# The second product's features as two halves apart, in an adjacency kernel with two layers

## The chip, the core and the metric

The kernel runs on one core of one Trainium2 chip. The metric is device time in microseconds for one execution: the median of the runs shown.

## The reference

x is 4096 x 256 (f32), adj is 4096 x 4096 with values 0 and 1. Two layers follow each other, each a residual and a layer norm over 256 features:

```
hidden = x @ W0 + b;   A = (adj != 0);   deg = column sums of A
x1 = layernorm(x + (A @ hidden) / deg)

mx    = x1 @ W1                       (mobius_matvec: scaled rows of mx, with |x1| and |mx|)
gamma = max(2 / (1 - |XW|^2), 1e-15)
denom = adj @ (gamma - 1);  nom = adj @ (gamma * XW);  alpha = row sums of adj
out   = layernorm(x1 + expmap0(relu(logmap0(mobius_scalar_mul(alpha, midpoint(nom / denom))))))
```

The two products with the 4096 x 4096 matrix (A @ hidden, and adj @ [gamma * XW, gamma - 1, 1]) are nearly all of the arithmetic.

## The kernel before

Rows are cut into T = 32 tiles of P = 128, four tiles to a block (C = 4, Q = 8 blocks). adj is read twice, in CHUNKS = 64 chunks of 512 x 512 each time, by SP's queue into raw; each chunk of the first pass becomes marks (VectorE, mark, L572) and then ring (ScalarE, convert, L293), in the second pass raw goes to ring at once (L293). ring holds three chunks in the type f32r; four f32r column tiles of a chunk are the weights of TensorE.

Features are held as a high part (rounded to f32r) and a low part (the rest), and both are multiplied, so that the sum keeps its precision. In the **first product** (chunk0, L430) one matmul has 512 moving columns: 256 high and 256 low features of one tile, which lie T * F elements apart, and writes 512 columns of a bank. In the **second product** (chunk1, L455 and L457; for the last two blocks chunk1_by_tile, L476 and L477) each weight tile is used by two matmuls: the low part with four extra columns (G = 260: gamma - 1 in high and low, a one for the row sum, a zero), and the high part (256), both added into columns 0 to 259 of the same bank. Each is one run of consecutive elements. A chunk is 16 matmuls in the first product and 32 in the second.

Between the products each of the last eight chunks of the first product has transposes (L486) and dense products (L496, plain f32) between its groups of matmuls. VectorE computes weights of the tiles (weigh, L668), GpSimd writes the high tiles (high_features, L232 to L237), VectorE the low ones (low_features, L692 to L707). They are written into feats, over the first product's features, so both functions wait on chunk_done until TensorE is through with what they overwrite. TensorE starts chunk q of the second product's first block after feats_ready q + 1 (L445).

ScalarE evicts a finished tile of the second product in store_sums (L334 to L340) as one ACTIVATE of 260 columns, which counts up sums_stored; VectorE's tail (midpoint, L777) reads the features and the extra columns from it. Every engine's program is written out by hand in the order in which it runs, with semaphores between the engines.

## Time and profile before

| | |
|---|---|
| median of 3 runs | 562.08 us |
| the runs | 562.08, 567.55, 558.94 us |
| the profiled execution | 561.52 us |
| its span, first to last instruction | 559.7 us |
| mean granted TensorE clock | 0.990 |
| TensorE, VectorE, ScalarE, GpSimd busy | 542.8, 365.1, 352.6, 104.2 us |

Busy time is the sum over instructions of the time they were at work; for TensorE matmuls overlap, so the time from one start to the next is shorter than the duration shown. L numbers are lines of the kernel before; in the changed kernel the same statements stand a few lines lower.

### The profile page before, as it was taken

Reading aid. Unit: us, or ns where it says so; the run is one execution under the profiler, and the core shown is the slowest. Engines: PE = TensorE matmul, PEld = TensorE weight load, DVE = VectorE, ACT = ScalarE, POOL = GpSimd, SP = SyncE. Lnnn points to the kernel's source line nnn. Section 1 sums busy time; section 2 is a strip of 40 time slices with the busy share of each in tenths; the row PEclk is TensorE's granted clock in tenths of the full one; section 3 lists DMA queues with packets and bytes.
Section 4 is the critical chain, followed back from the end, with each engine's and each line's share of the span. In section 5 each row is a group of like instructions: output and inputs, shape, how many; then the busy total and the mean of one; then the engine's idle time right before and its main releaser. Section 6 shows DMA issues by size and latency. Waiting matters only on the chain.

```text
span 559.7 us, 9431 instructions
## 1 busy us (share of the span) xinstructions
PE 542.8 (97%) x3406; PEld 492.7 (88%) x3406; DVE 365.1 (65%) x1465; ACT 352.6 (63%) x417; POOL 104.2 (19%) x112
## 2 busy tenths in 40 slices
PE   9999999999999999999999999999999999999990
PEld 7888787888888888888888999999999999999990
DVE  2898887867795949899778850056204564376566
ACT  3655555565655555677786784586556767598752
POOL 4740000000000000022397530031003020021111
PEclk9999999999999999999999999999999999999995
DMA  7979899989986777800015578768777786868780
GB/s 302 397 280 383 321 367 376 343 339 376 367 350 277 317 284 283 318 2 0 1 46 196 213 274 268 286 227 324 281 292 261 279 294 248 288 236 294 262 310 19
DMA packets 22862, 148.06 MB, mean 265 GB/s; under 512 B 2464, under 2 KB 3104, under 8 KB 6432
## 3 DMA queue, kind: packets, MB, share of 16 engines
q1 hardware_dynamic: 22528, 147.07, 70.1%
q8 instruction: 27, 0.44, 0.3%
q10 hardware_dynamic: 288, 0.39, 0.3%
q14 instruction: 19, 0.16, 0.1%
HBM read 143.26 MB, written 4.19 MB: 263 GB/s over the span
## 4 chain that ended last, share of the span: by engine, by line
PE 70%; DVE 15%; DMA 8%; POOL 3%; issue 2%; ACT 0%; POOLq 0%; DVEq 0%; ACTq 0%
PE banks L430 21%; PE banks L455 16%; PE banks L457 16%; DMA raw<-in_adj_cols_dram 8%; DVE marks L572 6%; PE banks L476 5%; PE banks L477 5%; PE banks L414 5%; DVE nodes L599 2%; POOL feats L236 2%; DVE stats L592 2%; DVE nodes L620 2%; POOL mx_norm L222 1%; PE banks L496 1%; PE banks L514 1%
## 5 line engine op out<-in xcount | busy, mean ns | idle before, releaser
L430 PE MATMUL banks<-feats,ring 128*128 128x512 f32 x1024 | 242.0, 394 | 1.6 <-DVE nodes L582 1.6
L430 PEld LDWEIGHTS banks<-feats,ring 128*128 128x128 f32 x1024 | 191.1, 188 | 41.0 <-issue 2.4
L455 PE MATMUL banks<-feats,ring 128*128 128x260 f32 x768 | 182.8, 284 | 0.7 <-DVE nodes L582 0.7
L457 PE MATMUL banks<-feats,ring 128*128 128x256 f32 x768 | 182.1, 279 | 0.0
L293 ACT ACTIVATE ring<-marks 128x2048 fp32r<-128x2048 uint8 x64 | 122.6, 1916 | 85.6 <-PE banks L430 83.9
L572 DVE TENSOR_SCALAR_CACHE_REDUCE marks<-raw 128x512 uint8<-128x512 f32 x256 | 159.6, 682 | 23.9 <-DMA raw<-in_adj_cols_dram 23.4
L293 ACT ACTIVATE ring<-raw 128x2048 fp32r<-128x2048 f32 x64 | 121.5, 1909 | 60.9 <-PE banks L457 54.3
L457 PEld LDWEIGHTS banks<-feats,ring 128*128 128x128 f32 x768 | 145.8, 190 | 0.1
L455 PEld LDWEIGHTS banks<-feats,ring 128*128 128x128 f32 x768 | 144.2, 188 | 1.3 <-DVE nodes L582 0.9
L768 DVE SCALAR_TENSOR_TENSOR x1T_sb<-wide 128x256 f32<-128x256 f32 x32 | 13.5, 422 | 77.0 <-ACT wide L340 76.8
L476 PE MATMUL banks<-feats,ring 128*128 128x260 f32 x256 | 60.6, 283 | 0.0
L477 PE MATMUL banks<-feats,ring 128*128 128x256 f32 x256 | 60.6, 279 | 0.0
L222 POOL TENSOR_TENSOR roots<-spread,exponents 128x8 f32<-128x8 f32 x8 | 13.2, 1644 | 228.2 <-DVEq L551 228.2
L477 PEld LDWEIGHTS banks<-feats,ring 128*128 128x128 f32 x256 | 48.6, 190 | 0.0
L476 PEld LDWEIGHTS banks<-feats,ring 128*128 128x128 f32 x256 | 48.1, 188 | 0.0
L222 POOL TENSOR_TENSOR triple_roots<-triple,halves 128x4 f32<-128x4 f32 (+3 forms) x16 | 21.0, 1328 | 133.2 <-DVEq L551 133.2
L236 POOL TENSOR_SCALAR feats<-wide,scale 128x256 fp32r<-128x256 f32 x32 | 31.1, 989 | 6.3 <-DVEq L690 6.3
L414 PE MATMUL banks<-w_sb,wide 128*128 128x256 f32 x128 | 28.6, 385 | 0.1
L271 ACT ACT_TABLE_LOAD x21 | 26.9, 1283 | 2.0 <-PEq L923 1.6
L414 PEld LDWEIGHTS banks<-w_sb,wide 128*128 128x128 f32 x128 | 24.5, 193 | 4.0 <-DMA wide<-in_x_cols_dram 0.3
L213 POOL TENSOR_TENSOR feats<-nodes,feats 128x256 fp32r<-128x256 f32 x32 | 22.5, 731 | 11.1 <-ACT feats L282 10.9
L582 DVE TENSOR_TENSOR nodes<-banks,nodes 128x256 f32<-128x256 f32 x32 | 12.3, 420 | 17.6 <-ACT nodes L305 16.9
(123 smaller groups left out, 419.6 us busy)
## 6 DMA issues: line engine op xcount, KB each, us to landing
raw<-in_adj_cols_dram SPq DMA_DIRECT2D x112, 1024.0 KB, 5.3
raw<-in_adj_tail_dram SPq DMA_DIRECT2D x16, 1024.0 KB, 6.3
wide<-in_x_dram SPq DMA_DIRECT2D x4, 1024.0 KB, 8.8
wide<-in_x_cols_dram SPq DMA_DIRECT2D x7, 512.0 KB, 12.3
out_dram<-nodes SPq DMA_DIRECT2D x7, 512.0 KB, 9.2
wide<-in_x_cols_dram SPq DMA_DIRECT2D x2, 256.0 KB, 4.3
w_sb<-in_w_dram ACTq DMA_DIRECT2D x1, 256.0 KB, 3.8
w_sb<-in_w_dram SPq DMA_DIRECT2D x1, 256.0 KB, 5.4
```

The costliest lines, as they stand in the source:

```text
L213: pool.tensor_tensor(both[:, 1, t, :], hid[:, t % HIDS, :], both[:, 0, t, :].bitcast(F32), ALU.subtract).then_inc(split_done, 1)
L222: pool.tensor_tensor(dst, src, exponent, ALU.pow).then_inc(pow_done, 1)
L236: pool.tensor_scalar(high[:, t, :], mx[:, t, :], one["scale"][:, t:t + 1], None, ALU.mult)\
L271: act.activation(one["warm"][:, 1:2], one["warm"][:, 0:1], which).then_inc(warmed, 1)
L293: act.activation(ring[:, n % RING, :, :], src, ACT.Copy).then_inc(ring_ready, 1)
L414: last = pe.matmul(banks[:, t % BANKS, 0:F], xT[:, q, c, k, :], w0_sb[:, k, :], start=(k == 0), stop=(k == KT - 1))
L430: last = pe.matmul(acc[:, i, :].rearrange("p (s f) -> p s f", s=2), ring[:, n % RING, c, i * P:(i + 1) * P], both[:, :, C * q + c, :], sta ...
L455: pe.matmul(acc[:, i, 0:G], columns, low[:, t, 0:G], start=(t == 0), stop=False)
L457: last = pe.matmul(acc[:, i, 0:F], columns, high[:, t, :], start=False, stop=(t == T - 1))
L476: pe.matmul(acc[:, i, 0:G], columns, low[:, t, 0:G], start=(t == 0), stop=False)
L477: last = pe.matmul(acc[:, i, 0:F], columns, high[:, t, :], start=False, stop=(t == T - 1))
L572: last = dve.tensor_scalar(marks[:, n % BYTES, c, :], raw[:, n % RAW, c, :], 0.0, None, ALU.not_equal, ALU.add, accum_out=deg_parts[:, C * ...
```

## The change

high becomes two halves of 128 features, the second half T * 128 elements behind the first; low becomes two halves of 128 features and two extra columns each, at a pitch of HW = 136 elements a tile (before: 272 for 260), the second half T * HW behind the first. The extra columns are gamma - 1 (high) and the one behind the first half, gamma - 1 (low) and the zero behind the second. A low matmul reads two runs of 130 and still writes one run of 260. A high matmul reads two runs of 128 and writes columns 0 to 127 and 130 to 257. store_sums puts the columns back into the old order of sums with two ACTIVATEs. The waits of high_features and low_features on chunk_done are set for the new places.

```diff
--- before.py
+++ after.py
@@ -20,7 +20,8 @@
 BANKS = 8
 KT = F // P
 G = F + 4
-LW = F + 16
+H = F // 2
+HW = H + 8
 
 F32 = mybir.dt.float32
 F32R = mybir.dt.float32r
@@ -56,7 +57,7 @@
         def sem(name):
             return ctx.enter_context(nc.semaphore(name))
 
-        feats = sb("feats", [P, T * (F + LW)], F32R)
+        feats = sb("feats", [P, T * F + 2 * T * HW], F32R)
         nodes = sb("nodes", [P, T, F])
         wide = sb("wide", [P, T * G])
         ring = sb("ring", [P, RING, C, W], F32R)
@@ -89,8 +90,9 @@
         sums = wide[:, :].rearrange("p (t g) -> p t g", t=T)
         hid = nodes[:, T - HIDS:T, :]
         both = feats[:, 0:2 * T * F].rearrange("p (s t f) -> p s t f", s=2, t=T)
-        high = feats[:, 0:T * F].rearrange("p (t f) -> p t f", t=T)
-        low = feats[:, T * F:].rearrange("p (t g) -> p t g", t=T)
+        high = feats[:, 0:T * F].rearrange("p (s t f) -> p s t f", s=2, t=T)
+        low = feats[:, T * F:].rearrange("p (s t g) -> p s t g", s=2, t=T)
+        halves_of = "p (s f) -> p s f"
 
         banks = ctx.enter_context(nc.psum_tensor("banks", [P, BANKS, 512], F32))
         acc = banks[:, 0:C, :]
@@ -231,9 +233,10 @@
 
             def high_features(q, weights):
                 pool.wait_ge(scale_ready, weights)
-                pool.wait_ge(chunk_done, CHUNKS - Q + q + 1)
+                pool.wait_ge(chunk_done, CHUNKS - Q + Q // 2 + q // 2 + 1)
                 for t in range(C * q, C * (q + 1)):
-                    pool.tensor_scalar(high[:, t, :], mx[:, t, :], one["scale"][:, t:t + 1], None, ALU.mult)\
+                    pool.tensor_scalar(high[:, :, t, :], mx[:, t, :].rearrange(halves_of, s=2),
+                                       one["scale"][:, t:t + 1], None, ALU.mult)\
                         .then_inc(hi1_done, 1)
 
             pool.wait_ge(const_ready, 3)
@@ -337,7 +340,10 @@
                     wait_tile(Q + b, c)
                 else:
                     act.wait_ge(chunk_done, CHUNKS + end_of_tile(t) + 1)
-                act.activation(sums[:, t, :], acc[:, c, 0:G], ACT.Copy).then_inc(sums_stored, 1)
+                evicted = acc[:, c, 0:G].rearrange(halves_of, s=2)
+                act.activation(sums[:, t, F:G].rearrange(halves_of, s=2), evicted[:, :, H:H + 2], ACT.Copy)
+                act.activation(sums[:, t, 0:F].rearrange(halves_of, s=2), evicted[:, :, 0:H], ACT.Copy)\
+                    .then_inc(sums_stored, 1)
 
             def rectify(g):
                 act.wait_ge(signs_ready, g + 1)
@@ -452,9 +458,9 @@
                     for c in range(C):
                         t = C * q + c
                         columns = ring[:, n % RING, c, i * P:(i + 1) * P]
-                        pe.matmul(acc[:, i, 0:G], columns, low[:, t, 0:G],
+                        pe.matmul(acc[:, i, 0:G], columns, low[:, :, t, 0:H + 2],
                                   start=(t == 0), stop=False)
-                        last = pe.matmul(acc[:, i, 0:F], columns, high[:, t, :],
+                        last = pe.matmul(acc[:, i, 0:G].rearrange(halves_of, s=2)[:, :, 0:H], columns, high[:, :, t, :],
                                          start=False, stop=(t == T - 1))
                     if i == C - 1:
                         last.then_inc(chunk_done, 1)
@@ -473,8 +479,9 @@
                 for k in range(K):
                     t = K * half + k
                     columns = by_tile[:, k * P:(k + 1) * P]
-                    pe.matmul(acc[:, i, 0:G], columns, low[:, t, 0:G], start=(t == 0), stop=False)
-                    last = pe.matmul(acc[:, i, 0:F], columns, high[:, t, :], start=False, stop=(t == T - 1))
+                    pe.matmul(acc[:, i, 0:G], columns, low[:, :, t, 0:H + 2], start=(t == 0), stop=False)
+                    last = pe.matmul(acc[:, i, 0:G].rearrange(halves_of, s=2)[:, :, 0:H], columns, high[:, :, t, :],
+                                     start=False, stop=(t == T - 1))
                 last.then_inc(chunk_done, 1)
 
             def transpose_x1(u):
@@ -691,18 +698,18 @@
 
             def low_features(q):
                 at = slice(C * q, C * (q + 1))
-                dve.wait_ge(chunk_done, CHUNKS - Q + min(q + 2, Q))
-                copied = begin(dve.tensor_copy(low[:, at, F], one["gamma1"][:, at]))
-                dve.memset(low[:, at, F + 1:F + 2].bitcast(F32), 1.0)
-                dve.memset(low[:, at, F + 3:F + 4].bitcast(F32), 0.0)
+                dve.wait_ge(chunk_done, CHUNKS - Q + min(Q // 2 + (q + 1) // 2 + 1, Q))
+                copied = begin(dve.tensor_copy(low[:, 0, at, H], one["gamma1"][:, at]))
+                dve.memset(low[:, 0, at, H + 1:H + 2].bitcast(F32), 1.0)
+                dve.memset(low[:, 1, at, H + 1:H + 2].bitcast(F32), 0.0)
                 dve.wait_ge(step, copied)
-                dve.tensor_tensor(low[:, at, F + 2], one["gamma1"][:, at], low[:, at, F].bitcast(F32),
+                dve.tensor_tensor(low[:, 1, at, H], one["gamma1"][:, at], low[:, 0, at, H].bitcast(F32),
                                   ALU.subtract)
                 for t in range(C * q, C * (q + 1)):
                     dve.wait_ge(hi1_done, t + 1)
-                    last = dve.scalar_tensor_tensor(out=low[:, t, 0:F], in0=mx[:, t, :],
+                    last = dve.scalar_tensor_tensor(out=low[:, :, t, 0:H], in0=mx[:, t, :].rearrange(halves_of, s=2),
                                                     scalar=one["scale"][:, t:t + 1],
-                                                    in1=high[:, t, :].bitcast(F32),
+                                                    in1=high[:, :, t, :].bitcast(F32),
                                                     op0=ALU.mult, op1=ALU.subtract)
                 last.then_inc(feats_ready, 1)
 
```

On ScalarE, the first blocks of the second product: the evictions of four tiles among the conversions (wide holds sums, banks is the accumulator). Before:

```order
L293 ACTIVATE ring<-raw 128x2048 x3
L340 ACTIVATE wide<-banks 128x260 x4
L293 ACTIVATE ring<-raw 128x2048 x8
L340 ACTIVATE wide<-banks 128x260 x4
L293 ACTIVATE ring<-raw 128x2048 x2
```

And with the change:

```order
L296 ACTIVATE ring<-raw 128x2048 x3
L344 ACTIVATE wide<-banks 128x4
L345 ACTIVATE wide<-banks 128x256
L344 ACTIVATE wide<-banks 128x4
L345 ACTIVATE wide<-banks 128x256
L344 ACTIVATE wide<-banks 128x4
L345 ACTIVATE wide<-banks 128x256
L344 ACTIVATE wide<-banks 128x4
L345 ACTIVATE wide<-banks 128x256
L296 ACTIVATE ring<-raw 128x2048 x8
```

Each eviction has become two instructions, in the same place between the same conversions; nothing else moves on ScalarE.

On TensorE, inside a chunk of the second product (the shape is that of the output). With the change:

```order
L461 MATMUL banks<-feats,ring 128x260
L463 MATMUL banks<-feats,ring 128x2x128
L461 MATMUL banks<-feats,ring 128x260
L463 MATMUL banks<-feats,ring 128x2x128
```

The number and order of the matmuls are those of before (L455, L457); the output of the high one is now two runs. GpSimd's and VectorE's instructions keep their number and order too; the operands of L236 and L703 become 2 x 128, and the numbers in their waits change.

## Rows read from the trace of the kernel before

**Rows 1.** The page: busy time of each engine, and the chain that ended last.
```profile
PE 542.8 (97%) x3406; PEld 492.7 (88%) x3406; DVE 365.1 (65%) x1465; ACT 352.6 (63%) x417; POOL 104.2 (19%) x112
...
PE 70%; DVE 15%; DMA 8%; POOL 3%; issue 2%; ACT 0%; POOLq 0%; DVEq 0%; ACTq 0%
```
**Rows 2.** Groups by form: count | busy us, mean ns of one | idle before.
```profile
L430 PE MATMUL banks<-feats,ring 128*128 128x512 f32 x1024 | 242.0, 394 | 1.6 <-DVE nodes L582 1.6
...
L455 PE MATMUL banks<-feats,ring 128*128 128x260 f32 x768 | 182.8, 284 | 0.7 <-DVE nodes L582 0.7
L457 PE MATMUL banks<-feats,ring 128*128 128x256 f32 x768 | 182.1, 279 | 0.0
...
L236 POOL TENSOR_SCALAR feats<-wide,scale 128x256 fp32r<-128x256 f32 x32 | 31.1, 989 | 6.3 <-DVEq L690 6.3
...
L340 ACT ACTIVATE wide<-banks 128x260 f32<-128x260 f32 x32 | 11.5, 380 | 14.0 <-PE banks L477 8.8 <-PE banks L457 5.3
...
L276 ACT ACTIVATE fun<-arg 128x2 f32<-128x2 f32 x8 | 1.5, 189 | 2.3 <-DVEq L556 2.3
```
**Rows 3.** Windows of 10 us, first and second product: length, engines' busy, PEclk, DMA, GB/s.
```profile
100.00:110.00 10.00, 10.00 (x46) 8.27 (x45) 7.97 (x27) 5.75 (x3) 0.00 (x0) 1.00 0.92 336
...
340.00:350.00 10.00, 10.00 (x87) 10.00 (x86) 0.00 (x0) 4.38 (x4) 0.00 (x0) 1.00 0.83 271
```
**Rows 4.** Timeline of ScalarE, first product (start us, us, [idle before, releaser]).
```profile
100.73 1.92 ACT L293 ACTIVATE ring<-marks 128x2048 fp32r<-128x2048 uint8 x1 [1.71 <-PE banks L430]
...
118.86 1.92 ACT L293 ACTIVATE ring<-marks 128x2048 fp32r<-128x2048 uint8 x1 [1.71 <-PE banks L430]
```
**Rows 5.** Timeline of ScalarE, second product.
```profile
330.65 1.91 ACT L293 ACTIVATE ring<-raw 128x2048 fp32r<-128x2048 f32 x1 [1.87 <-PE banks L457]
332.47 0.64 ACT L340 ACTIVATE wide<-banks 128x260 f32<-128x260 f32 x2
...
338.22 1.91 ACT L293 ACTIVATE ring<-raw 128x2048 fp32r<-128x2048 f32 x1 [1.66 <-PE banks L457]
...
357.15 1.91 ACT L293 ACTIVATE ring<-raw 128x2048 fp32r<-128x2048 f32 x1 [1.87 <-PE banks L457]
```
**Rows 6.** Timeline, the end of TensorE's work.
```profile
546.11 0.28 PE L477 MATMUL banks<-feats,ring 128*128 128x256 f32 x1
546.43 0.39 ACT L340 ACTIVATE wide<-banks 128x260 f32<-128x260 f32 x1 [5.10 <-PE banks L477]
546.92 0.16 DVE L793 TENSOR_TENSOR den<-wide 128x2 f32<-128x2 f32 x1 [2.63 <-ACT wide L340]
```
**Rows 7.** Timeline of TensorE between the products.
```profile
276.89 1.89 PE L496 MATMUL banks<-w_sb 128*128 128x256 f32 x8
...
284.93 1.89 PE L496 MATMUL banks<-w_sb 128*128 128x256 f32 x8
...
292.98 1.89 PE L496 MATMUL banks<-w_sb 128*128 128x256 f32 x8
294.52 4.02 PE L430 MATMUL banks<-feats,ring 128*128 128x512 f32 x16
...
301.30 0.39 PE L455 MATMUL banks<-feats,ring 128*128 128x260 f32 x1 [0.68 <-DVE nodes L582]
```
**Rows 8.** Timeline of GpSimd between the products.
```profile
270.58 1.64 POOL L222 TENSOR_TENSOR roots<-spread,exponents 128x8 f32<-128x8 f32 x1 [3.67 <-DVEq L551]
...
277.14 3.24 POOL L222 TENSOR_TENSOR mx_norm<-mx_square,halves 128x8 f32<-128x8 f32 x2 [4.92 <-DVEq L551]
281.40 11.96 POOL L236 TENSOR_SCALAR feats<-wide,scale 128x256 fp32r<-128x256 f32 x12 [1.02 <-DVEq L690]
...
294.99 7.90 POOL L236 TENSOR_SCALAR feats<-wide,scale 128x256 fp32r<-128x256 f32 x8
```
**Rows 9.** Timeline of VectorE between the products.
```profile
286.77 0.28 DVE L695 CAST feats<-gamma 128x4 fp32r<-128x4 f32 x1
...
298.59 0.17 DVE L695 CAST feats<-gamma 128x4 fp32r<-128x4 f32 x1
...
329.17 0.48 DVE L703 SCALAR_TENSOR_TENSOR feats<-wide,scale,feats 128x256 fp32r<-128x256 f32 x1 [0.21 <-POOL feats L236]
```

## The prediction

> **What bounds the kernel now.** I read the page first. TensorE is busy 97% of the span, VectorE 65%, ScalarE 63% and GpSimd 19% [rows 1], and the chain that ended last runs through TensorE for 70% of the span, the rest mostly around the middle and the tail [rows 1]. The groups then say what TensorE does: 1024 matmuls of the first product with 512 columns (L430), and 2048 of the second, half with 260 columns and half with 256 (L455 and L457, 768 each, and 256 each of the same two in the last blocks, L476 and L477) [rows 2]. In both products the granted clock is 1.00, the level of 2.4 GHz, and TensorE shows no idle time [rows 3]. So what a second-product matmul costs from start to start is what counts: 1 ns on each of 2048 is 2.05 us.
>
> A busy time per matmul overlaps the next one, so I take the cadence from ScalarE's ring conversions, each released by the end of a chunk. In the first product five chunks take 118.86 - 100.73 = 18.13 us, 3.626 us each; over 16 matmuls that is **226.6 ns for 512 columns** [rows 4]. In the second five take 357.15 - 338.22 = 18.93 us, 3.786 us each; over 16 pairs that is **236.6 ns for 516 columns in two matmuls, 118.3 ns each** [rows 5]. The first product's moving operand already is two runs (256 of the high part, 256 of the low part, far apart), the second's is one run. These two cadences are the nearest thing the trace has to a test of the change.
>
> **Part 1: moving operands of two runs, 2048 matmuls.** At one column per cycle of 2.4 GHz a column takes 0.417 ns. The pair's 516 columns take 215.0, which leaves 21.6, or 10.8 ns for each one-run matmul. The first product's 512 take 213.3, which leaves 13.3 for a two-run matmul. If the difference belongs to the second run, a run costs r = 13.3 - 10.8 = 2.5 ns, and the change costs 2048 x 2.5 = 5.1 us. If r is nothing, the same two cadences are met by a start of 8.3 ns and 0.426 ns a column (8.3 + 512 x 0.426 = 226.6; 16.6 + 516 x 0.426 = 236.6), and the change costs 0. So the ends are 0 and +5.1 us. No row divides them, since each end is one reading of the same two cadences; I take the middle, 1.25 ns, **+2.6 us**.
>
> One more row widens this upward. The 260-column matmul is busy 5 ns longer than the 256-column one (284 against 279) [rows 2], where four columns at 0.417 are 1.7. An odd end of a run thus seems to cost about 3.3 ns. The low operand now has two such ends (130 and 130) for one: 1024 x 3.3 = 3.4 us more. Together with r = 2.5 that makes 8.5 us. Below nothing, no row excludes a gain; the first product is the cheaper per column, 226.6 / 512 = 0.443 ns against 0.459, and that price is the second rival.
>
> The Trainium skill (TensorE: Matmul & The Clock Gate, Back-to-back issue gap) gives a warm start-to-start gap of N / 2.4 plus about 2.5 ns. The trace agrees with that in the form only: 118.3 ns is 8 ns above it for 258 columns. If its slope holds here, the column is not the dearer one, and the sum goes to the +5.1 us end rather than to 0.
>
> **Part 2: the split eviction on ScalarE.** Each of 32 tiles now takes two ACTIVATEs, one of 4 elements and one of 256, for one of 260 (380 ns) [rows 2]. The nearest small one is of 128x2, 189 ns [rows 2], so the added work is 32 x 0.19 = 6.1 us of ScalarE time. It lies under TensorE: ScalarE sits idle 1.87 us before each conversion [rows 5], and the four tiles of a block add 0.8. Without that cover it would cost up to 6.1. Only the last tile's eviction is on the path: TensorE's last matmul starts at 546.11, the eviction at 546.43, VectorE's den at 546.92 [rows 6]. It becomes later by at most the small one's 0.19 us, at least by nothing. Two of 260 in a row take 0.64, not 0.76 [rows 5], so neighbours overlap a little; I take the upper part, **+0.15 us**. What waits behind it is the whole tail of VectorE, which shifts by as much.
>
> **Part 3: moved waits.** The new layout puts a high tile over two places of the first product's features, so high_features waits for chunk counts 61, 61, 62, 62, 63, 63, 64, 64 (before: 57 to 64), and low_features for 61, 62, 62, 63, 63, 64, 64, 64 (before: 58 to 64). A chunk's last L430 matmul starts one cadence (0.23) ahead of the dense product that follows it, and a matmul of 512 is busy 0.39 [rows 2], so counts 61, 62 and 63 are reached about 0.17 after the rows at 276.89, 284.93 and 292.98: at 277.1, 285.1 and 293.2 [rows 7]. Count 64 is reached when the 16 matmuls from 294.52 are over, before 299 [rows 7]. GpSimd starts its first 12 high tiles at 281.40, held by the weights and not by TensorE, so groups 0 to 2 begin about 281.4, 285.4 and 289.4, against 277.1, 277.1 and 285.1; groups 3 and 4 from 294.99, about 295.0 and 299.0, against 285.1 and 293.2 [rows 8]. Low group 0 begins after the first high tiles (needed: 277.1), group 1 at 286.77 (285.1), group 2 behind it (285.1), group 3 at 298.59 (293.2) [rows 9]; every later group of both begins after 305. The closest margin is 1.6 us. **Cost 0**; the cover is the computation of the weights. If it were gone, the VectorE queue would hold low_features(1) and behind it mx_lengths, weigh and add_low, for which TensorE already waits 0.68 us at 301.30 [rows 7].
>
> **Part 4: two-run operands on GpSimd and VectorE.** The 32 high tiles (989 ns each on average) and the 32 low tiles (552 ns) keep their elements [rows 2]. GpSimd's power on 8 elements in two runs of 4 takes 1.64 us, and two on 8 elements in one run 3.24 us [rows 8], so a run costs it nothing that shows. Twelve high tiles, one power and the weights stand ahead of the wait at 301.30: at 0 to 50 ns a tile that wait grows by 0 to 0.6 us; I take **+0.2**. Later there is slack: the last low tile ends at 329.17 + 0.48 = 329.65 [rows 9], and the chunk that needs it starts when the one before is done, just ahead of the conversion at 330.65 [rows 5], some 0.7 us later, of which four high tiles would take 0.2.
>
> **Sum.** 2.6 + 0.15 + 0 + 0.2 = +2.95 us on the profiled execution's 561.52 us (span 559.7 and 1.8 around it): **564.5 us**. The median of the runs shown is 562.08, 0.56 above that execution, and the runs scatter from 558.94 to 567.55, so a change of under 2% (11.2 us) is about what cannot be told from none here. Own range of this forecast: 561.9 (run free) to 570.4 (r = 2.5 and the odd ends: 561.52 + 8.5 + 0.35).
>
> **Rival 1, slower by over 2%: a run starts like a matmul.** If TensorE pays for a new run in the operand, or for the gap of two columns that the high matmul now leaves in its output, what a start costs (10.8 ns), 2048 x 10.8 = 22.1 us, 584 us. It decides from 5.5 ns per matmul (11.2 / 2048). For it: no matmul here writes two runs, so no row bounds what that costs. Against it: the first product's two-run operand pays 13.3 ns in all, so the operand alone cannot do it; the output must. A far worse form is that short runs fall to the pace of the dense products, whose operands are plain f32: eight of L496 take 294.52 - 292.98 = 1.54 us, 192 ns each for 256 columns [rows 7], which on all would be 2048 x 74 = 152 us, 713 us. Chance of the two together 0.13, nearly all on the first.
>
> The rule that speaks for this rival is in the Trainium skill (PSUM — Partial Sum Buffer, Specifications): any non-contiguous access pattern slows matmuls significantly. Every output of the kernel before is one run, so no run here shows it.
>
> **Rival 2, faster: two runs are fed better.** If two runs make the second product as cheap per column as the first, the pair takes 516 x 0.443 = 228.4 ns, 8.2 less, and 1024 pairs give 8.4 us: 553.5 us with the 0.35 of parts 2 and 4. For it: the cadences. Against it: they are explained by one start fewer. A gain of over 2% would need half of the 10.8 ns removed. Chance 0.13, of it 0.05 beyond 2%.
>
> **Rival 3, a new stall in the middle.** If two-run writes cost GpSimd and VectorE 0.2 us a tile, 12 tiles add 2.4 us before 301.30, and the last four 0.8, 0.1 beyond the slack: 564.5 + 2.3 = 566.8 us. Against it: the two powers above. Chance 0.06.
>
> **How the numbers follow.** The forecast has 0.68. Predicted 564.5. The range takes the forecast's own, rival 3, the upper half of rival 2 and the scatter of the runs: 556 to 573; it leaves out rival 1 and the gains beyond 556, under 0.2. Faster by over 2%: 0.05; slower: 0.13; within 2%: 0.82.
>
> **What would show it.** The conversions of ScalarE in the second product give the price at once: 3.786 us a chunk now, 3.786 + 32 x 0.00125 = 3.83 by the forecast (3.79 at r = 0, 3.87 at 2.5), 4.13 by rival 1, 3.65 by rival 2; the first product must stay at 3.626. The mean busy time of the high matmul against the low one tells whether output or operand pays. TensorE's wait on add_low near 301 should stay under 1.5 us, GpSimd's high tiles near 0.99 us, and no wait of high_features or low_features should be released by TensorE. The prediction is wrong if a chunk takes over 3.93 or under 3.72 us, or if a wait on chunk counts appears.

## The result and the profile after

The changed kernel takes **564.72 us** in the median of 5 runs (563.34 to 567.88), the kernel before 560.17 us in 5 runs (558.94 to 567.55; the three of the table among them). The ratio is **1.0084, 95% interval 1.0056 to 1.0111**: by the ratio 4.7 us slower (3.1 to 6.2), measurable but under 2%; the two medians lie 4.6 us apart. The profiled execution of the change took 564.72 us with a span of 562.9 us.

The page of the changed kernel: busy time of each engine, then the groups of TensorE's two products, of ScalarE's split eviction and of GpSimd's high tiles (by form; count, busy us, mean ns).

```profile
PE 545.7 (97%) x3406; PEld 496.4 (88%) x3406; DVE 366.8 (65%) x1465; ACT 354.9 (63%) x449; POOL 103.9 (18%) x112
...
L436 PE MATMUL banks<-feats,ring 128*128 128x512 f32 x1024 | 241.4, 393 | 0.0
...
L461 PE MATMUL banks<-feats,ring 128*128 128x260 f32 x768 | 186.0, 285 | 1.4 <-DVE nodes L589 1.4
L463 PE MATMUL banks<-feats,ring 128*128 128x256 f32 x768 | 185.2, 282 | 0.0
...
L482 PE MATMUL banks<-feats,ring 128*128 128x260 f32 x256 | 61.3, 283 | 0.0
...
L238 POOL TENSOR_SCALAR feats<-wide,scale 128x256 fp32r<-128x256 f32 x32 | 30.8, 977 | 6.8 <-DVEq L697 6.8
...
L344 ACT ACTIVATE wide<-banks 128x4 f32<-128x4 f32 x32 | 5.4, 168 | 13.6 <-PE banks L483 9.0 <-PE banks L463 4.6
```

and the same form of the last blocks in the kernel before:

```profile
L476 PE MATMUL banks<-feats,ring 128*128 128x260 f32 x256 | 60.6, 283 | 0.0
```

Each matmul overlaps the next of its form, so the busy time of one form is nearly the length of its stage. Against [rows 2] the first six blocks take 186.0 us for 182.8, 3.2 more over 768 pairs, 4.2 ns each; the last two 61.3 for 60.6, 0.7 more over 256 pairs, 2.7 ns each. A pair in the last two blocks thus loses less than one in the first six; the last part of the experiments comes back to this. The first product is unchanged. The cadence says it more exactly. ScalarE's conversions in the changed kernel, first product, five chunks apart:

```profile
98.70 1.92 ACT L296 ACTIVATE ring<-marks 128x2048 fp32r<-128x2048 uint8 x1 [1.71 <-PE banks L436]
...
116.84 1.92 ACT L296 ACTIVATE ring<-marks 128x2048 fp32r<-128x2048 uint8 x1 [1.71 <-PE banks L436]
```

and second product, six chunks apart:

```profile
338.12 1.92 ACT L296 ACTIVATE ring<-raw 128x2048 fp32r<-128x2048 f32 x1 [1.65 <-PE banks L463]
...
361.25 1.92 ACT L296 ACTIVATE ring<-raw 128x2048 fp32r<-128x2048 f32 x1 [1.94 <-PE banks L463]
```

18.14 / 5 = 3.628 us, as in [rows 4]; 23.13 / 6 = **3.855 us instead of the 3.786 of [rows 5]**, 240.9 ns for a pair of matmuls instead of 236.6, 4.3 ns more. The granted clock in a window of 10 us stayed at 1.00:

```profile
340.00:350.00 10.00, 10.00 (x85) 10.00 (x84) 0.00 (x0) 4.18 (x4) 0.00 (x0) 1.00 0.75 248
```

Where the time of the profiled executions went follows from three marks, in the timelines of the changed kernel (TensorE between the products, then the end):

```profile
297.73 0.36 PE L461 MATMUL banks<-feats,ring 128*128 128x260 f32 x1 [0.60 <-DVE nodes L589]
...
300.67 0.39 PE L461 MATMUL banks<-feats,ring 128*128 128x260 f32 x1 [0.76 <-DVE nodes L589]
...
549.26 0.28 PE L483 MATMUL banks<-feats,ring 128*128 128x256 f32 x1
549.57 0.17 ACT L344 ACTIVATE wide<-banks 128x4 f32<-128x4 f32 x1 [5.15 <-PE banks L483]
549.64 0.38 ACT L345 ACTIVATE wide<-banks 128x256 f32<-128x256 f32 x1
550.12 0.16 DVE L800 TENSOR_TENSOR den<-wide 128x2 f32<-128x2 f32 x1 [2.81 <-ACT wide L345]
```

The first low matmul after the wait for the second tile of sums starts at 300.67 (301.30 in [rows 7]), the last matmul at 549.26 (546.11 in [rows 6]): 248.59 us for 244.81, **+3.8 us inside the second product**. The tail from the last matmul to the end of the span is 13.64 us for 13.59. The span is 3.2 us longer, not 3.8, because the part ahead of 300.67 was 0.6 us shorter in this execution. That part is a sum of two differences. The last matmul of the first product's 56th chunk starts at 236.03 instead of 238.06, 2.0 us earlier: the profiled execution of before has 1.6 us of waits in the first product that the one of the change has not (L430 in [rows 2], L436 above). From there to the mark it is 1.4 us more, 64.6 for 63.2; in it lie a wait of 1.0 us ahead of a transpose (L493), which before has not, and 0.7 us more of waits in front of the two starts above. Neither belongs to the change for certain: the section on the prediction compares that stretch over more executions.

### The profile page after: what moved, and what is told of

The parts are those of the page before. It is cut to its first block, busy times and chain, and to the rows that moved or that the text cites. A ratio compares the mean times of both kernels' runs of the same rounds, so it can differ in the third digit from the quotient of the medians.

```text
span 562.9 us, 9463 instructions
## 1 busy us (share of the span) xinstructions
PE 545.7 (97%) x3406; PEld 496.4 (88%) x3406; DVE 366.8 (65%) x1465; ACT 354.9 (63%) x449; POOL 103.9 (18%) x112
## 4 chain that ended last, share of the span: by engine, by line
PE 80%; DVE 11%; POOL 3%; DMA 3%; issue 2%; ACT 0%; POOLq 0%; DVEq 0%; SPq 0%; ACTq 0%
PE banks L436 31%; PE banks L461 16%; PE banks L463 16%; PE banks L482 6%; PE banks L483 5%; PE banks L420 5%; DMA raw<-in_adj_cols_dram 2%; DVE nodes L606 2%; POOL feats L238 2%; DVE stats L599 2%; DVE nodes L627 2%; DVE marks L579 1%; DMA wide<-in_x_cols_dram 1%; POOL mx_norm L224 1%; PE banks L503 1%
## 5 line engine op out<-in xcount | busy, mean ns | idle before, releaser
L436 PE MATMUL banks<-feats,ring 128*128 128x512 f32 x1024 | 241.4, 393 | 0.0
L436 PEld LDWEIGHTS banks<-feats,ring 128*128 128x128 f32 x1024 | 191.3, 188 | 38.7
L461 PE MATMUL banks<-feats,ring 128*128 128x260 f32 x768 | 186.0, 285 | 1.4 <-DVE nodes L589 1.4
L463 PE MATMUL banks<-feats,ring 128*128 128x256 f32 x768 | 185.2, 282 | 0.0
L482 PE MATMUL banks<-feats,ring 128*128 128x260 f32 x256 | 61.3, 283 | 0.0
L483 PE MATMUL banks<-feats,ring 128*128 128x256 f32 x256 | 61.3, 280 | 0.0
L238 POOL TENSOR_SCALAR feats<-wide,scale 128x256 fp32r<-128x256 f32 x32 | 30.8, 977 | 6.8 <-DVEq L697 6.8
```

Of the source, the lines that this page charges most:

```text
L238: pool.tensor_scalar(high[:, :, t, :], mx[:, t, :].rearrange(halves_of, s=2), one["scale"][:, t:t + 1], None, ALU.mult)\
L436: last = pe.matmul(acc[:, i, :].rearrange("p (s f) -> p s f", s=2), ring[:, n % RING, c, i * P:(i + 1) * P], both[:, :, C * q + c, :], sta ...
L461: pe.matmul(acc[:, i, 0:G], columns, low[:, :, t, 0:H + 2], start=(t == 0), stop=False)
L463: last = pe.matmul(acc[:, i, 0:G].rearrange(halves_of, s=2)[:, :, 0:H], columns, high[:, :, t, :], start=False, stop=(t == T - 1))
L482: pe.matmul(acc[:, i, 0:G], columns, low[:, :, t, 0:H + 2], start=(t == 0), stop=False)
L483: last = pe.matmul(acc[:, i, 0:G].rearrange(halves_of, s=2)[:, :, 0:H], columns, high[:, :, t, :], start=False, stop=(t == T - 1))
```

## The experiments

Every experiment was timed in 3 rounds beside the kernel before on the same chip. Its chunk of the second product is read as above, from two conversions six chunks apart, and compared with 3.786 us (before) and 3.855 us (the change). The diffs are cut to the lines that carry the idea: the same edit stands in chunk1_by_tile for the last two blocks, and the writers of the features and their waits follow the layout. The theories after the result: **IN**, each further run of a moving operand costs TensorE 2.5 ns (the prediction's reading of the cadences) to 3.7 ns (a first reading of the change's trace); **OUT**, the gap in the high matmul's output costs it; later **END**, **START**, **SECOND RUN**, **PLACE** and **LENGTH**, each said in the expectation that first names it.

### The output in two runs alone

From the change, both operands made one run again (the low one of 260 in the new column order):

```diff
-                        pe.matmul(acc[:, i, 0:G], columns, low[:, :, t, 0:H + 2],
+                        pe.matmul(acc[:, i, 0:G], columns, low_runs[:, t, 0:G],
...
-                        last = pe.matmul(acc[:, i, 0:G].rearrange(halves_of, s=2)[:, :, 0:H], columns, high[:, :, t, :],
+                        last = pe.matmul(acc[:, i, 0:G].rearrange(halves_of, s=2)[:, :, 0:H], columns, high[:, t, :],
```

> Only the output of the high matmul is in two runs (columns 0 to 127 and 130 to 257); both moving operands are one run again, the low one of 260 in the new column order, and the eviction is split as in the change. Theory OUT (the gap in the output is what costs): the chunk of the second product stays near the change's 3.855 us, start to start about 3.7 ns longer behind the high matmul, some +4 us. Theory IN (each further run of a moving operand costs 2.5 to 3.7 ns): the chunk falls back to 3.786 us and the time to that of before plus 0.1 us for the split eviction.

Measured: 559.83 us against 559.38, ratio 1.0006 (0.9996 to 1.0015). ScalarE's conversions:

```profile
336.47 1.91 ACT L297 ACTIVATE ring<-raw 128x2048 fp32r<-128x2048 f32 x1 [1.60 <-PE banks L464]
...
359.19 1.91 ACT L297 ACTIVATE ring<-raw 128x2048 fp32r<-128x2048 f32 x1 [1.87 <-PE banks L464]
```

22.72 / 6 = 3.787 us. The output's gap costs nothing, and OUT falls. The split eviction costs nothing that shows either: the interval ends at 0.8 us over before. The Trainium skill (PSUM — Partial Sum Buffer, Specifications (TRN2)) says that any non-contiguous access pattern slows matmuls significantly; an output of two runs of 128 columns with two columns between them does not do so here.

### The high operand in two runs alone

From the kernel before:

```diff
-        high = feats[:, 0:T * F].rearrange("p (t f) -> p t f", t=T)
+        high = feats[:, 0:T * F].rearrange("p (s t f) -> p s t f", s=2, t=T)
...
-                        last = pe.matmul(acc[:, i, 0:F], columns, high[:, t, :],
+                        last = pe.matmul(acc[:, i, 0:F], columns, high[:, :, t, :],
```

> Only the high matmul's moving operand is two runs of 128; its output is one run of 256, the low operand and the eviction are as before. Theory OUT: chunk 3.786 us, time as before. Theory IN: the chunk is 16 x 3.7 ns = 0.06 us longer, 3.845 us, +3.8 us in all (at 2.5 ns a run: 3.826 us, +2.6 us).

Measured: 559.73 us against 559.38, ratio 0.9996 (0.9964 to 1.0027), and

```profile
336.59 1.91 ACT L294 ACTIVATE ring<-raw 128x2048 fp32r<-128x2048 f32 x1 [1.66 <-PE banks L458]
...
359.31 1.91 ACT L294 ACTIVATE ring<-raw 128x2048 fp32r<-128x2048 f32 x1 [1.87 <-PE banks L458]
```

3.787 us. A second run of the high operand is free, and IN in its plain form falls too. The change's page shows this high matmul 3 ns busier (282 for 279) and the low one 1 ns (285 for 284 [rows 2]), and yet the high operand is free. The busy time of a matmul here also holds what its neighbour causes.

### Both operands in two runs, the output in one

From the change; this kernel leaves out the two columns between the halves of the high matmul's output, so that the second half of the high part is added to other columns than its own:

```diff
-                        last = pe.matmul(acc[:, i, 0:G].rearrange(halves_of, s=2)[:, :, 0:H], columns, high[:, :, t, :],
+                        last = pe.matmul(acc[:, i, 0:F], columns, high[:, :, t, :],
```

> Both moving operands are two runs, the eviction is split, but the high matmul writes columns 0 to 255 as one run, so that the high part is added to other columns than its own; number and size of everything else are the change's. Theory OUT: chunk 3.79 us. Theory IN: as the change, 3.855 us; its difference from the run with the high operand alone is the price of the low operand's second run (0.4 ns by the intervals in the change's trace, 2.5 ns if all runs cost alike).

Measured: 563.76 us against 559.38, ratio 1.0081 (1.0066 to 1.0096), and

```profile
338.13 1.92 ACT L296 ACTIVATE ring<-raw 128x2048 fp32r<-128x2048 f32 x1 [1.65 <-PE banks L463]
...
361.26 1.92 ACT L296 ACTIVATE ring<-raw 128x2048 fp32r<-128x2048 f32 x1 [1.94 <-PE banks L463]
```

3.855 us, the whole of the change's loss. With the two runs before, the **low operand's two runs of 130** are what costs, 4.3 ns a pair. A low operand in two runs beside a high one in a single run wasn't tried, so that it needs the high operand's second run as well is not excluded.

### The first product's operand in one run

From the kernel before:

```diff
-        both = feats[:, 0:2 * T * F].rearrange("p (s t f) -> p s t f", s=2, t=T)
+        both = feats[:, 0:2 * T * F].rearrange("p (t s f) -> p s t f", s=2, t=T)
+        pair = feats[:, 0:2 * T * F].rearrange("p (t g) -> p t g", t=T)
...
-                        last = pe.matmul(acc[:, i, :].rearrange("p (s f) -> p s f", s=2),
+                        last = pe.matmul(acc[:, i, :],
...
-                                         both[:, :, C * q + c, :],
+                                         pair[:, C * q + c, :],
```

> The kernel before, with the first product's features stored tile by tile (high and low of a tile side by side), so that its moving operand is one run of 512 instead of two of 256; the second product is untouched apart from later waits of low_features. Theory IN with r = 2.5 ns: 224.1 ns a matmul, a chunk of the first product 3.586 us instead of 3.626, 1024 x 2.5 = 2.6 us less than before. Theory OUT (or a price per column): 3.626 us, no change.

Measured: 559.81 us against 559.38, ratio 1.0012 (0.9983 to 1.0040). Conversions of the first product, five chunks apart:

```profile
98.91 1.92 ACT L294 ACTIVATE ring<-marks 128x2048 fp32r<-128x2048 uint8 x1 [1.71 <-PE banks L431]
...
117.04 1.92 ACT L294 ACTIVATE ring<-marks 128x2048 fp32r<-128x2048 uint8 x1 [1.71 <-PE banks L431]
```

18.13 / 5 = 3.626 us, to the digit that of [rows 4]. One run or two makes no difference to 512 columns. The 2.5 ns of the prediction are not the price of a run.

### What is it about the low runs? Their length, their ends, their place

Four kernels: the change with a pitch of 144 for 136; the change with low runs of 128 (this kernel leaves out the four extra columns; its low output is two runs too, and the eviction puts constants in their place); the kernel before with its one run padded to 264; the change with its two runs padded to 132.

```diff
-HW = H + 8
+HW = H + 16
```

> The change with a pitch of 144 elements (576 bytes) instead of 136 (544 bytes) a tile in the low halves, so that every run starts at a multiple of 64 bytes; now the runs of odd tiles start at an odd multiple of 32. low_features waits one or two chunks longer (a stall of TensorE of up to 1 us between the products may come with it). Theory START (a run that starts off such a multiple costs): chunk of the second product 3.786 us, as before, instead of 3.855. Theory END (a run of 130 has a ragged end, and two of them cost twice) or SECOND RUN (the low operand pays for its second run as such): 3.855 us.

Measured: 567.13 us against 559.36, ratio 1.0160 (1.0105 to 1.0216), and

```profile
336.98 1.92 ACT L296 ACTIVATE ring<-raw 128x2048 fp32r<-128x2048 f32 x1 [1.71 <-PE banks L463]
...
360.42 1.92 ACT L296 ACTIVATE ring<-raw 128x2048 fp32r<-128x2048 f32 x1 [1.99 <-PE banks L463]
```

3.907 us, 244.2 ns a pair, **7.5 ns over before** where the change has 4.3. (The odd multiples of 32 in the expectation are where the runs start in the change itself, at 544 bytes a tile; at 576 all start at multiples of 64, counted from the start of the buffer.) Nobody expected that: the better aligned pitch is the dearer one. START falls, and an END or a SECOND RUN that asks only for the length does not explain it either.

```diff
-                        pe.matmul(acc[:, i, 0:G], columns, low[:, :, t, 0:H + 2],
+                        pe.matmul(acc[:, i, 0:G].rearrange(halves_of, s=2)[:, :, 0:H], columns, low[:, :, t, 0:H],
```

> The change with the four extra columns left out of the low matmul: low and high both read two runs of 128 and write two runs of 128; the eviction takes constants in place of the extra columns. Theory END: no run has a ragged end, the pair takes 512 x 0.417 = 213.3 ns of columns and two starts and is cheaper than the 236.6 of before by 1.7 for the columns and 3 to 4 for the one ragged end left there, 231 to 232 ns, chunk 3.69 to 3.71 us. Theory SECOND RUN: 240.9 - 1.7 = 239.2 ns, chunk 3.83 us. Theory START: 236.6 - 1.7 = 234.9 ns, chunk 3.76 us.

Measured: 559.85 us against 559.36, ratio 1.0025 (0.9997 to 1.0053), and

```profile
337.24 1.92 ACT L296 ACTIVATE ring<-raw 128x2048 fp32r<-128x2048 f32 x1 [1.57 <-PE banks L463]
...
359.92 1.92 ACT L296 ACTIVATE ring<-raw 128x2048 fp32r<-128x2048 f32 x1 [1.87 <-PE banks L463]
```

3.780 us, 236.2 ns for 512 columns. Before would be 236.7 - 1.7 = 235.0 without its four extra columns, so runs of 128 at the same pitch still cost 1.2 ns a pair, but not 4.3. All three theories miss: END said 3.69 to 3.71, SECOND RUN 3.83, START 3.76.

```diff
-                        pe.matmul(acc[:, i, 0:G], columns, low[:, t, 0:G],
+                        pe.matmul(acc[:, i, 0:G + 4], columns, low[:, t, 0:G + 4],
```

> The kernel before with the low matmul padded by zeros from 260 to 264 columns, one run. Theory END with a unit of 32 bytes (8 elements): 264 is a full number of units, so the pair costs 1.7 more for columns and 3 to 4 less for the end, 234 to 235 ns, chunk 3.75 us. END with a unit of 64 bytes: still ragged, 238.3 ns, 3.81 us; the same where raggedness does not matter.

Measured: 561.50 us against 559.36, ratio 1.0030 (1.0017 to 1.0042), and

```profile
336.84 1.92 ACT L293 ACTIVATE ring<-raw 128x2048 fp32r<-128x2048 f32 x1 [1.68 <-PE banks L457]
...
359.72 1.92 ACT L293 ACTIVATE ring<-raw 128x2048 fp32r<-128x2048 f32 x1 [1.90 <-PE banks L457]
```

3.813 us, 238.3 ns: four columns more cost 1.7 ns, about 0.42 each. So 260 columns have no ragged end of 3.3 ns that 264 lacks; 264 columns would still be ragged for a unit of 64 bytes, but then the runs of 128 above, full by either unit, should have been the cheap ones, and they took 236.2 ns and not 231 to 232. The prediction's other reading, 0.426 ns a column, is not decided by this: it asks for 1.70 ns where 0.417 asks for 1.67, and a pair is read here to 0.1. The Trainium skill (TensorE: Matmul & The Clock Gate, Back-to-back issue gap) has a slope of N / 2.4 for a matmul by itself, with which the 1.7 ns agree; the fixed part is larger here.

```diff
-                        pe.matmul(acc[:, i, 0:G], columns, low[:, :, t, 0:H + 2],
+                        pe.matmul(acc[:, i, 0:M], columns, low[:, :, t, 0:H + 4],
```

> The change with both low runs padded by zeros from 130 to 132 columns (528 bytes, a multiple of 16 but not of 32 or 64). Theory END with a unit of 16 bytes: both ends become full, the pair costs 240.9 + 1.7 - (4.3 or more) = 238.3 ns or less, chunk 3.81 us or less. END with a larger unit, SECOND RUN and START: 242.6 ns, chunk 3.88 us.

Measured: 565.41 us against 559.36, ratio 1.0093 (1.0073 to 1.0113), and

```profile
336.33 1.92 ACT L297 ACTIVATE ring<-raw 128x2048 fp32r<-128x2048 f32 x1 [1.68 <-PE banks L464]
...
359.51 1.92 ACT L297 ACTIVATE ring<-raw 128x2048 fp32r<-128x2048 f32 x1 [1.96 <-PE banks L464]
```

3.863 us, 241.5 ns, 3.1 ns more than one run of the same 264 columns. That meets neither END with 16 bytes (3.81) nor the others (3.88). At this pitch two runs cost 1.2, 4.3 and 3.1 ns a pair over one run of as many columns, for lengths of 128, 130 and 132: no rule of length alone.

The Trainium skill (SBUF — State Buffer, Specifications (TRN2)) names 16-byte cachelines, each new one with a penalty. By that, runs of 132 columns (33 lines) that start at multiples of 544 bytes (34 lines) cross no line more than one run of 264 would; the measured 3.1 ns is not such a crossing.

### Distance of the halves, place of the weights, pitch

The pitch of 144 had changed three things: where each tile starts, how far the halves lie apart, and where ring lies behind the features. Three variants of the change and one of the kernel before take them apart.

```diff
-        low = feats[:, T * F:].rearrange("p (s t g) -> p s t g", s=2, t=T)
+        low = feats[:, T * F:].rearrange("p (t s g) -> p s t g", s=2, t=T)
```

> The change with the two low runs of a tile side by side: pitch 272 elements a tile, as before, the second run 136 elements (544 bytes) behind the first instead of 4352 (17,408 bytes). Number, length and columns of the runs are the change's. Theory LENGTH (two runs of 130 cost 4.3 ns more than one of 260 wherever they lie): chunk 3.855 us. Theory PLACE (the cost comes from where the two runs lie to each other): another value, 3.786 us if near runs are free.

Measured: 562.66 us against 559.44, ratio 1.0053 (1.0035 to 1.0072), and

```profile
336.87 1.92 ACT L296 ACTIVATE ring<-raw 128x2048 fp32r<-128x2048 f32 x1 [1.65 <-PE banks L463]
...
359.90 1.92 ACT L296 ACTIVATE ring<-raw 128x2048 fp32r<-128x2048 f32 x1 [1.92 <-PE banks L463]
```

3.838 us, 239.9 ns: 3.2 ns over before. Near runs are not free and not the change's price either.

```diff
+FAR = T * (H + 16)
...
-        low = feats[:, T * F:].rearrange("p (s t g) -> p s t g", s=2, t=T)
+        low = feats[:, T * F:].rearrange("p (s r) -> p s r", s=2)[:, :, 0:T * HW].rearrange("p s (t g) -> p s t g", t=T)
```

> The change with its pitch of 136, but the second low half 4608 elements (18,432 bytes) behind the first, as in the run with a pitch of 144, whose chunk took 3.906 us. If the distance of the two runs sets the price, 3.906 us; if the pitch, that is where each tile starts, 3.855 us. The buffers behind the features lie 2 KB higher, as there.

Measured: 563.40 us against 559.44, ratio 1.0062 (1.0044 to 1.0080), and

```profile
336.96 1.92 ACT L297 ACTIVATE ring<-raw 128x2048 fp32r<-128x2048 f32 x1 [1.66 <-PE banks L464]
...
360.09 1.92 ACT L297 ACTIVATE ring<-raw 128x2048 fp32r<-128x2048 f32 x1 [1.94 <-PE banks L464]
```

```diff
+        spare = sb("spare", [P, 2 * T * 8])
```

> The change with 2 KB a partition left unused behind the features, so that ring and all later buffers lie where they do in the run with a pitch of 144; features exactly as in the change. If the place of the weights against the features sets the price, the chunk moves from 3.855 us towards 3.906; if only the features' own places count, it stays at 3.855 us.

Measured: 563.42 us against 559.44, ratio 1.0074 (1.0043 to 1.0106), and

```profile
336.60 1.92 ACT L297 ACTIVATE ring<-raw 128x2048 fp32r<-128x2048 f32 x1 [1.65 <-PE banks L464]
...
359.73 1.92 ACT L297 ACTIVATE ring<-raw 128x2048 fp32r<-128x2048 f32 x1 [1.94 <-PE banks L464]
```

Both: 23.13 / 6 = 3.855 us, exactly the change's. Neither 1 KB more between the halves nor 2 KB more ahead of ring matters. What is left of the pitch of 144 is the pitch itself: where in memory each tile's runs start.

The last of the four starts from the kernel before:

```diff
-LW = F + 16
+LW = F + 8
```

> The kernel before with the low tiles at a pitch of 264 elements (1056 bytes) instead of 272 (1088), still one run of 260; all other buffers stay where they are. Theory LENGTH: 3.786 us, as before. Theory PLACE for one run too: another value; a lower one would be a gain over the kernel before.

Measured: 560.88 us against 559.44, ratio 1.0021 (1.0002 to 1.0040), and

```profile
336.55 1.92 ACT L293 ACTIVATE ring<-raw 128x2048 fp32r<-128x2048 f32 x1 [1.66 <-PE banks L457]
...
359.35 1.92 ACT L293 ACTIVATE ring<-raw 128x2048 fp32r<-128x2048 f32 x1 [1.88 <-PE banks L457]
```

3.800 us, 237.5 ns: even one run of 260 costs 0.8 ns a pair more at this pitch. The price is one of PLACE, small for one run and larger for two. No kernel tried was faster than the one before.

### One layout, different tiles and a different order

The averages hide two things that the same traces show. First, pairs of one kernel differ by their tile. From the start of one low matmul to the next, over blocks 1 to 5 (20 pairs a tile), the kernel before repeats 237.6, 235.8, 234.2 and 239.2 ns over tiles 0 to 3, then 4 to 7 and so on, each pair within about 1 ns of its mean. The kernels with the high operand alone and with the output alone in two runs show the same four numbers within 0.1 ns. With low runs of 128 the first eight tiles take

| tile | 0 | 1 | 2 | 3 | 4 | 5 | 6 | 7 |
|---|---|---|---|---|---|---|---|---|
| pair, ns | 236.2 | 240.0 | 240.0 | 231.8 | 237.0 | 235.9 | 236.3 | 232.8 |

and then the same again. Tiles 1 and 5 have the same number of columns, the same two runs and weights from the same columns of a chunk in ring, and differ by 4.1 ns: the features' own places count inside one kernel too. The pattern repeats after 4 tiles at pitches of 272 and 144 elements, after 8 at 264 and for the runs of 128 at 136, after 16 in the change. In bytes each of these is a multiple of 256 (4 x 1088 is 17 x 256, 4 x 576 is 9 x 256, 8 x 1056 is 33 x 256, 8 x 544 is 17 x 256).

Second, the last two blocks go through the same features in another order: sixteen tiles one after the other, with weights 512 bytes apart, where the first six go through four tiles four times, with weights 2 KB apart. By form:

```profile
L476 PE MATMUL banks<-feats,ring 128*128 128x264 f32 x256 | 61.1, 284 | 0.0
```

for one run of 264,

```profile
L483 PE MATMUL banks<-feats,ring 128*128 128x264 f32 x256 | 62.3, 287 | 0.0
```

for two runs of 132, and for one run of 260 at a pitch of 264

```profile
L476 PE MATMUL banks<-feats,ring 128*128 128x260 f32 x256 | 61.3, 284 | 0.0
```

where before has 60.6; before takes 236.7 ns a pair in both orders, so the order alone costs nothing. The same changed layout costs another price here: by the starts of the low matmuls 2.5 ns a pair for the change (4.3 in the first six blocks), 5.0 for two runs of 132 (3.1), 2.5 for the pitch of 264 (0.8). So such a layout has no one price; what follows what, or where the weights lie, counts too. Which of the two it is wasn't tried.

All the cadences together (ns a pair; "over" is against one run of as many columns at a pitch of 272, by 0.417 a column; last column, 768 and 256 pairs against before, and the medians):

| low operand | first six blocks: pair, over | last two blocks: pair, over | us by both, by medians |
|---|---|---|---|
| one run of 260, pitch 272 (before) | 236.7, 0 | 236.7, 0 | 0, 0 |
| one run of 264, pitch 272 | 238.3, 0 | 238.3, 0 | 1.7, 2.1 |
| one run of 260, pitch 264 | 237.5, 0.8 | 239.2, 2.5 | 1.3, 1.4 |
| two of 128, pitch 136 | 236.2, 1.2 | 237.5, 2.5 | -0.1, 0.5 |
| two of 130, side by side, pitch 272 | 239.9, 3.2 | 240.0, 3.3 | 3.4, 3.2 |
| two of 132, pitch 136 | 241.5, 3.1 | 243.3, 5.0 | 5.4, 6.1 |
| two of 130, pitch 136 (the change) | 240.9, 4.3 | 239.2, 2.5 | 3.9, 4.6 |
| two of 130, pitch 144 | 244.2, 7.5 | 244.1, 7.5 | 7.7, 7.8 |

**Shown**: the loss comes with the low operand's two runs and not with the output or the high operand's two runs; it goes from 3.2 to 7.5 ns with the places of equally long runs, differs between tiles of one kernel, and doesn't change when the halves lie 1 KB farther apart or ring 2 KB farther back. **Open**: the rule by which a place becomes dear. Starts at multiples of 64 bytes are the dearest (pitch 144) and free (the high operand's two runs), so it is not that alignment alone. Whether it is where a run ends, where the second run takes over from the first, or how the low operand meets the high one, the weights or the tile ahead of it wasn't tried; the last two blocks speak for the weights or the tile ahead having a part.

## Why the prediction was right, and where it was not

The forecast was 564.5 us, +2.95 us, range 556 to 573, within 2% the likeliest. The time and the direction hold; that 564.5 lands 0.2 us from the 564.72 measured is luck. The sum starts from the profiled execution's 561.52, 1.4 us above the 560.17 that the kernel before has over five runs, and the change was put 1.6 to 1.8 us too low. The two errors cancel. The steps:

- **What bounds the kernel.** Right: TensorE's cadence. The two stages of the second product are 3.2 and 0.7 us longer, 3.9 in all, and 3.8 lie between the marks; the ratio says 4.7 (3.1 to 6.2). The two kernels with the halves 1 KB farther apart and with ring 2 KB farther back, whose chunks take as long as the change's, are 4.0 us over before by their medians.
- **Part 1, the term and its reason.** The term was 2.6 us and measured about 4: under-sized, inside its ends of 0 and 8.5. Its reason failed. "A run costs r = 2.5 ns" is refuted twice (high operand and first product: each 0). "0.426 ns a column", with which the change would cost nothing, is refuted as the account of the change by the loss itself; as a price of a column it stays undecided. The extra of the 260-column matmul, "an odd end of a run costs about 3.3 ns", is refuted by the padding to 264 and by the runs of 128, which saved nothing. Two cadences had been solved for two unknowns, with a model in which the place of an operand had no term, while the trace of before already had pairs of 234.2 to 239.2 ns by their tile. That the middle of two wrong readings came near is luck. The first product's 13.3 ns against 10.8 a start stay unexplained; they aren't runs.
- **Part 2, eviction.** Right. The small ACTIVATE takes 168 ns (0.19 taken); the big one starts 0.07 us behind it; from the last matmul to den it is 0.86 us for 0.81, +0.05 where 0.15 was taken. The 5.4 us on ScalarE stay under TensorE.
- **Part 3, moved waits.** Right: no wait on chunk_done shows ahead of a high or low tile. The releasers of L238 are the weights (DVEq L697, 6.8 us for 6.3), as before.
- **Part 4, two-run writes.** Right on its price, which is nothing: 977 ns a high tile for 989. TensorE waits 0.60 and 0.76 us for add_low in the middle, 1.4 in all, where it waited 0.7; yet the second wait ends at 300.67, 0.6 us earlier than before. The sum of these waits is 1.2 us in the run with the high operand alone and 0.6 in the one padded to 264. From the last matmul of the first product's 56th chunk to the first of the second product's second chunk it is 65.3 us before and 66.7 with the change, but 65.6, 65.2 and 65.2 in the kernels with both operands in two runs, with the halves 1 KB farther apart and with ring 2 KB farther back, which write the same two-run features. So the 1.4 us belong to this execution, and the cost of the writes is 0.3 us at most.
- **Rival 1** needed 5.5 ns a matmul, 11 a pair; the worst place seen has 7.5. It stated that the output must pay if anything does: it was the operand. **Rival 2** would have shown 3.65 us a chunk; nothing ran below 3.78. **Rival 3** didn't come.
- **A sign that misled.** The busy time of the high matmul against the low one was to tell whether output or operand pays. It grew by 3 ns on the high matmul and 1 ns on the low one; what pays is the low operand.

## What to carry to other kernels

Read a moving operand's price from the start-to-start cadence of a long stage, as two far-apart releases of another engine divided by the matmuls between them: it resolves 0.1 ns, where the busy time of a matmul misplaces it. Then split it by tile: if equal matmuls differ by their tile, the place of an operand is part of the price. A two-run access pattern is not dear or cheap as such; where its runs lie and in what order the tiles come is, so try a layout in place before arguing from another stage's. When two measurements are solved for two unknowns, a variant that moves one of them alone (padding by four columns, one run for two) tells more than either reading.

## What the runs showed of the hardware that was not expected

- The place of TensorE's moving operand has a price: equally long runs of 130 f32r columns cost a pair of matmuls 3.2, 4.3 or 7.5 ns by their pitch (272 side by side, 136, 144 elements), and one run of 260 costs 0.8 ns by a pitch of 264 for 272. Inside one kernel pairs differ by tile, 234.2 to 239.2 ns in the kernel before, 231.8 to 240.0 with low runs of 128.
- The same operands in another order of tiles and weights have another price: 2.5 ns for 4.3 in the change, 2.5 for 0.8 at the pitch of 264.
- Splitting an operand of 256 or 512 columns into two runs that start at multiples of 512 bytes (from the buffer's start) cost 0.0 ns, and so did two output runs with two columns between them.
- At a granted clock of 1.00 (2.4 GHz), four more columns took 1.7 ns a pair, about a cycle each; by 0.417 ns a column 10.8 ns a matmul are left in the second product, when every matmul loads 128 x 128 f32r weights.
